# Local attention's band mask: selections on the exponentials in place of a mask matmul on the scores

### Which function is being tuned?

```python
def local_attention(q, k, v):
    b, h, n, d = q.shape
    w = n // WINDOW
    bq = q.reshape(b, h, w, WINDOW, d) * QK_SCALE
    bk = k.reshape(b, h, w, WINDOW, d)
    bv = v.reshape(b, h, w, WINDOW, d)
    bk, bv = (look_around(bk), look_around(bv))
    ...
    sim = jnp.einsum('bhwid,bhwjd->bhwij', bq, bk)
    i = bt[:, :, None]
    j = btk[:, None, :]
    mask = (i < j) | (i > j + WINDOW) | (j == -1)
    sim = jnp.where(mask, -jnp.finfo(sim.dtype).max, sim)
    attn = jax.nn.softmax(sim, axis=-1)
    out = jnp.einsum('bhwij,bhwjd->bhwid', attn, bv)
    return out.reshape(b, h, n, d)

def _layer(x, wqkv, qs, ksc, wo, lg, lb, w1, b1, w2, b2):
    h = shift_token(x)
    q, k, v = jnp.split(h @ wqkv, 3, axis=-1)
    ...
    q = l2norm(q) * qs
    k = l2norm(k) * ksc
    q, k = rotary_xpos(q, k)
    o = local_attention(q, k, v)
    ...
    x = x + o @ wo
    h = shift_token(x)
    ...
    return x
...
for l in range(DEPTH):
    x = _layer(...)
...
x = x + 0.5 * _L0_ffn_ref(_layernorm(x, axis=-1), ...)
x = x + _L0_attn_ref(_layernorm(x, axis=-1), ...)
x = x + 0.5 * _L0_ffn_ref(_layernorm(x, axis=-1), ...)
```

### What was edited?

The exponentials outside the band are set to zero by GpSimd's affine selections, after ScalarE wrote them, and the scores no longer get the band table added to them. For each pair of heads there is one selection for each block of 128 queries, over two heads. The weighing of V waits for the selections of its heads. The tile ahead of the edge tile (one in each layer of the first block, and one in the second block) keeps its mask matmul with the edge table. GpSimd's part of stage C stands in the sorted list where stage C stands.

```diff
--- before.py
+++ after.py
@@ -260,6 +260,11 @@
 
     def is_edge(n):
         return tile_of(n) == EDGE
+
+    def masked_late(n):
+
+
+        return tile_of(n) != EDGE - 1
 
 
     group_at, groups = {}, []
@@ -396,7 +401,7 @@
         work_free = [sem(f"work_free{n}") for n in range(4)]
         s_ready, s_free, st_ready, o_ready, o_free = (sem(n) for n in ("s_ready", "s_free", "st_ready", "o_ready", "o_free"))
         st_free = [sem(f"st_free{n}") for n in range(2)]
-        hi_sem, copied_sem = sem("hi_done"), sem("k_copied")
+        hi_sem, copied_sem, masked_sem = sem("hi_done"), sem("k_copied"), sem("probs_masked")
         sq_sem, ss_sem, rope_sem, qk_sem = (sem(n) for n in ("sq_done", "ss_done", "rope_sum", "qk_done"))
         mv_sem, rstd_sem, hn_sem = sem("mv_done"), sem("rstd_done"), sem("hn_done")
         act_hi_sem, act_lo_sem = sem("act_hi"), sem("act_lo")
@@ -481,6 +486,7 @@
             sq_done, rope_sum, qk_done = Events(sq_sem, halves), Events(rope_sem, halves), Events(qk_sem, halves)
             ss_done = Events(ss_sem, halves)
             hi_done = Events(hi_sem, transposed)
+            masked = Events(masked_sem, [use for use in st_uses if masked_late(use[0])])
             copied = Events(copied_sem, [use for use in transposed if use[0] == "k"])
             mv_done, rstd_done, hn_done = (Events(x, of_stage("E1")) for x in (mv_sem, rstd_sem, hn_sem))
             act_chunks = [(item[1], m) for item in plan if item[0] in ("FA", "FB") for m in CHUNKS[item[0]]]
@@ -672,7 +678,6 @@
                         a, z = j % RQ, (j + 1) % RQ
                         mine = queries_of(j)
                         nq = (mine.stop - mine.start) // P
-                        band = c["band_edge_T" if tile_of(j) == EDGE - 1 else "band_bf"]
 
                         def queries(x, h):
                             if nq == 1:
@@ -684,9 +689,12 @@
                             out = bank[:, m, mine]
                             out3 = out.rearrange("p (t q) -> p t q", t=nq)
 
-                            eng.matmul(bank[:, m, 0:mine.stop], c["ident_bf"][:, :], band[:, 0:mine.stop], start=True,
-                                       stop=False)
-                            eng.matmul(out3, kA[:, h, a, :], queries(qA, h), start=False, stop=False)
+                            if masked_late(j):
+                                eng.matmul(out3, kA[:, h, a, :], queries(qA, h), start=True, stop=False)
+                            else:
+                                eng.matmul(bank[:, m, 0:mine.stop], c["ident_bf"][:, :], c["band_edge_T"][:, 0:mine.stop],
+                                           start=True, stop=False)
+                                eng.matmul(out3, kA[:, h, a, :], queries(qA, h), start=False, stop=False)
                             last = eng.matmul(out3, kB[:, h, a, :], queries(qB, h), start=False, stop=True)
                         last.then_inc(st_ready, 1)
 
@@ -694,6 +702,8 @@
 
                         eng.wait_ge(st.freed((j, 2 * g)), st.turn((j, 2 * g)))
                         eng.wait_ge(st.freed((j, 2 * g + 1)), st.turn((j, 2 * g + 1)))
+                        if masked_late(j):
+                            eng.wait_ge(masked.semaphore, masked.value((j, 2 * g + 1)))
                         eng.wait_ge(work.freed(("qkv", j, 2)), work.turn(("qkv", j, 2)))
                         out = ov.fill(eng, (j, g))
                         for m in range(H // 2):
@@ -1142,6 +1152,16 @@
                                 eng.wait_ge(work.freed(("qkv", n, g)), work.turn(("qkv", n, g)))
                                 eng.tensor_tensor(by_cos[:, g, :], by_cos[:, g, :], by_sin[:, g, :],
                                                   ALU.add).then_inc(rope_sem, 1)
+                        if stage == "C" and masked_late(n):
+                            mine = queries_of(n)
+                            for hp in range(HP):
+                                eng.wait_ge(st.freed((n, hp)), st.turn((n, hp)))
+                                for own in range(mine.start // P, mine.stop // P):
+                                    x = probs[:, n % 2, 2 * hp:2 * hp + 2, own * P:(own + 1) * P]
+                                    sign = 1 - 2 * own
+                                    last = eng.affine_select(out=x, in_=x, compare_op=ALU.is_ge, fill=0.0, base=0,
+                                                             pattern=[[0, 2], [sign, P]], channel_multiplier=-sign)
+                                last.then_inc(masked_sem, 1)
                         if stage == "AN":
                             eng.wait_ge(ss_done.semaphore, ss_done.value((n, 1)))
                             mine = slice(normed(n)[0] * H, 2 * H)
```

### What did one profiled run look like?

One profiled execution on the slowest core, in us unless ns is written; L12 is line 12 of the kernel. 1 busy time (PEld: TensorE's weight loads), 2 busy tenths in 40 slices (PEclk: granted clock), 3 DMA queues, 4 the chain that ended last, 5 costly groups with the idle time before them and its releaser, 6 DMA issues. The chain is left out here.

```text
span 1233.8 us, 17215 instructions; the slowest of 8 cores (1207.4 to 1233.8 us)
## 1 busy us (share of the span) xinstructions
PE 944.6 (77%) x6022; PEld 795.1 (64%) x6022; DVE 675.7 (55%) x1888; ACT 507.5 (41%) x912; POOL 458.4 (37%) x529
## 2 busy tenths in 40 slices
PE   2479998899989999652588899981367878677896
PEld 1358887888888898552455555551356768566786
DVE  4756755545667463314688777023366734458542
ACT  2334453534454443211235666751134553335541
POOL 1757553545546520133320200000556412655221
PEclk9667887777888887765678999995677998888998
DMA  6300001000110000014000000007001110001000
GB/s 145 102 13 10 10 8 53 7 12 7 35 41 12 7 10 12 13 57 111 0 1 1 1 2 10 1 27 169 2 23 35 52 50 15 6 27 35 5 19 28
DMA packets 56596, 36.08 MB, mean 29 GB/s; under 512 B 31043, under 2 KB 51904, under 8 KB 56512
## 3 DMA queue, kind: packets, MB, share of 16 engines
q1 hardware_dynamic: 56512, 34.99, 10.6%
HBM read 28.62 MB, written 3.28 MB: 26 GB/s over the span
## 5 line engine op out<-in xcount | busy, mean ns | idle before, releaser
L1180 POOL TENSOR_TENSOR ffn_actT_lo<-ffn_act,ffn_actT_hi 128x256 fp32r<-128x256 f32 (+1 forms) x84 | 57.7, 691 | 167.4 <-ACT ffn_actT_hi L922 166.6
L1143 POOL TENSOR_TENSOR ffn_room<-ffn_room 128x512 f32<-128x512 f32 x53 | 67.6, 1276 | 137.6 <-DVE ffn_room L1012 137.6
L636 PE MATMUL ffn_work_ps<-ffn_hnT_hi,ffn_w_hi 128*128 128x256 f32 (+1 forms) x336 | 104.1, 311 | 10.2 <-issue 9.3
L644 PE MATMUL ffn_work_ps<-ident,ffn_qk_twice 128*128 128x128 f32 x424 | 76.3, 348 | 39.0 <-POOL ffn_qk_twice L1156 38.6
L1156 POOL TENSOR_TENSOR ffn_qk_twice<-ffn_room,ffn_inv 128x1024 f32<-128x1024 f32 x53 | 102.3, 1950 | 2.1
L637 PE MATMUL ffn_work_ps<-ffn_hnT_lo,ffn_w_hi 128*128 128x256 f32 (+1 forms) x336 | 102.6, 306 | 0.0
L638 PE MATMUL ffn_work_ps<-ffn_hnT_hi,ffn_w_lo 128*128 128x256 f32 (+1 forms) x336 | 102.3, 305 | 0.0
L1853 DVE CUSTOM_DVE_ANT_0 attn_s_ps<-attn_s_ps,attn_rough_mask 128x512 f32<-128x512 f32 (+3 forms) x160 | 91.3, 628 | 16.5 <-PE attn_s_ps L1537 16.2
L875 ACT ACTIVATE ffn_probs<-ffn_st_ps 128x512 f32<-128x512 f32 (+1 forms) x108 | 59.4, 558 | 87.9 <-PE ffn_st_ps L690 87.2
L644 PEld LDWEIGHTS ffn_work_ps<-ident,ffn_qk_twice 128*128 128x128 f32 x424 | 65.4, 181 | 46.2 <-POOL ffn_qk_twice L1156 44.8
L1083 DVE SCALAR_TENSOR_TENSOR ffn_act<-ffn_work_ps,ffn_b,ffn_act 128x256 f32<-128x256 f32 (+1 forms) x84 | 38.6, 463 | 94.5 <-PE ffn_work_ps L638 79.2
(11 more groups left out here) (205 smaller groups left out, 2752.4 us busy)
## 6 DMA issues: line engine op xcount, KB each, us to landing
ffn_staged<-in_L_ffn_wqkv SPq DMA_DIRECT2D x16, 384.0 KB, 5.3
ffn_staged<-in_L_ffn_w SPq DMA_DIRECT2D x16, 341.0 KB, 3.2
ffn_rot<-in_rope_local SPq DMA_DIRECT2D x27, 128.0 KB, 3.8
ffn_x_shift<-ffn_x_tok SPq DMA_DIRECT2D x47, 63.5 KB
ffn_staged<-in_L_ffn_wo SPq DMA_DIRECT2D x8, 256.0 KB, 4.5
ffn_staged<-in_L_ffn_w SPq DMA_DIRECT2D x4, 384.0 KB, 3.8
ffn_x_tok<-in_L_attn_x SPq DMA_DIRECT2D x8, 128.0 KB, 3.8
ffn_staged<-in_L_ffn_w SPq DMA_DIRECT2D x4, 256.0 KB, 4.0
```

Of the source, the lines that this page charges most:

```text
L636: eng.matmul(out, ahi, bhi, start=(k == 0), stop=False)
L644: last = eng.transpose(bank[0:src.shape[1], m * P:(m + 1) * P], src, c["ident"][:, :])
```

### What were the times without the change?

| | |
|---|---|
| median of 3 runs | 1225.16 us (1224.6 to 1232.05) |
| the profiled execution | 1235.59 us; span of its slowest core (core 5) 1233.8 us |
| TensorE busy | 944.6 us (77%), 6022 matmuls |
| VectorE busy | 675.7 us (55%) |
| ScalarE busy | 507.5 us (41%) |
| GpSimd busy | 458.4 us (37%), 529 instructions |
| granted TensorE clock, mean of the core | 0.813 of full speed |

### Did it help?

Run time went up by 10.4%.

The changed kernel takes 1356.73 us (median of 5 runs, 1349.1 to 1382.06) against 1225.16 us before. The ratio is 1.104, with a 95% interval of 1.093 to 1.115: 128 us more at the middle of it (0.104 x 1225).

A forecast was written before the change was run, and what follows sets the result against it. Bounds: TensorE's in-order queue in the first local block, the chain through GpSimd in the second's first layer. Losses of 22 and 20 us, 42 less 12 absorbed, gave 30 us: 1255 us, range 1231 to 1286.

The forecast's parts named there:

- 192 mask matmuls are worth 25 us at most, and some of it is gained: TensorE, 24 tiles: each removed matmul worth an estimated 0.14 us, 1.1 us a tile, about 25 us if all on the path.
- In the first block TensorE's queue is the bound: First local block: TensorE is nearly saturated, so its in-order queue sets the pace.
- A selection takes 398 ns, eight a tile: GpSimd: 398 ns per 128x256 selection, eight on 20 tiles, four on four tiles; 3.2 us a tile.
- Order, not size, is the problem: GpSimd's queue: selections stand after two rotary sums and ahead of the inverse norms; that place, not their size, costs time.
- TensorE is kept from weighing V for 3.3 us in a stage of the first block: First block: weighing V waits for four selections until 249.6; without six mask matmuls it could have started at 246.3.
- So the stage ends 2.3 us later: First block: TensorE ends the stage about 2.3 us later; about eleven overlapping tiles, 11 x 2 = 22 us.
- The norms slip by 5 us: GpSimd: the last heads' exponentials hold back norms by 5 us; exposed on four second-block tiles, 20 us.
- The first block hides the slip: First block: the norms' slip of 5 us is expected to be mostly hidden.
- 22 and 20 us in the sum: Forecast losses: 22 us from eleven overlapped first-block tiles, 20 us from four second-block tiles with the norms' slip exposed.
- Tiles without overlap come to zero: Remaining tiles, not overlapped with a later tile's norms: 1.1 us gained against a like wait, about zero.
- 12 us of the loss is absorbed by other waits: Other waits are expected to shrink and give some loss back: 42 less 12 gives 30 us.

### Why was the prediction wrong?

The forecast was slower, 1255 us (1231 to 1286); the measured time is 1356.7 us. It had the direction right, and the order of GpSimd's queue as the problem. It had the loss at 30 us; by the medians it is 131 us. What failed is the price of TensorE's wait: the forecast took only the length of the wait, and left out that the matmuls behind it run at half the clock.

**The main cause.** TensorE's queue must wait, ahead of weighing V, for selections that stand behind other work in GpSimd's queue, and GpSimd's norms must in turn wait for exponentials that stand behind that weighing. Repeated on a second chip, the change took 1.1165 times the kernel before (140 us). On that same chip, with the same selections made beside the computation, so that TensorE never waited for them, the kernel took 1.0347 times (42 us). With neither masks nor selections, on another chip, it took 1.0115 times (14 us). The rest, some 84 us if the parts add, comes with TensorE's wait: from the idle time, from the clock that falls behind it, and from what it holds up. Making the selections shorter doesn't take it away: over 8 of each 128 columns, with the mask matmuls kept, they took 30.7 us of GpSimd's time instead of 67.4 us, and the kernel still took 1.083 times the time before.

Step by step:

- *192 mask matmuls are worth 25 us at most, and some of it is gained.* This failed in its sign. Taken out alone they made the kernel 14 us slower. In the one period of the second block that was looked at, TensorE's idle time at a wait for GpSimd's doubled q and k grew from 0.96 to 1.62 us, and the second eight transposes behind it ran at 1.2 GHz, 1.97 us against 1.09 us. Why the rest of the 14 us was lost stays open.
- *In the first block TensorE's queue is the bound.* This was read from its busy share, at a clock granted at 0.81 for 430 of the block's 545 us. That busy share alone doesn't show what sets the block's end; no run tested it for this block.
- *A selection takes 398 ns, eight a tile.* Right: 414 ns, 67 us in all.
- *Order, not size, is the problem.* Right for the larger part: with the short selections 8.3% of time was lost, against 11.65% with the full ones (measured on two chips). But size isn't nothing: the selections ahead of GpSimd's norms, with no wait of TensorE, cost up to 42 us, where the forecast had 20 us for the delay of the norms.
- *TensorE is kept from weighing V for 3.3 us in a stage of the first block.* Right for the length: it is idle for 2.77 us in the same stage after the change, and for 57.9 us ahead of all weighings.
- *So the stage ends 2.3 us later.* This is the step that failed, the term of the sum that was mis-sized in the first block. The stage, from its first score matmul to the end of its last, took 6.6 us before (243.56 to 250.2) and 10.9 us after (271.3 to 282.2): 4.3 us more. The weighing itself took 3.41 us instead of 2.06 us, since after the idle time the clock was granted at 0.50. The sum was done as if matmuls kept their pace. With 22 spare matmuls in the gap the weighing's pairs took 0.22 us instead of 0.43 us, and 30 us of the loss came back (a comparison across two chips, on which the kernel before took 1198.9 and 1199.6 us).
- *The norms slip by 5 us.* In the second block they slip by 7.8 us, for the same reason, and the period between two tiles' rotary sums went from 17.1 to 26.1 us, 9 us more, not 5, in the one overlapped period that both kernels' rows give. Weighing V after all the scores took the slip down to 2.9 us and gave back 28 us, across the same two chips.
- *The first block hides the slip.* TensorE's waits for the doubled q and k there rose only from 3.6 to 7.2 us, so this held. Yet each block lost 60 us, against 22 and 20 us in the sum. That the two losses came out alike owes something to chance: on this chip the clock was granted at 0.81 in the first block before, and in part of the second block after. On the second chip, without such stretches after the change, an estimate (1333.8 us cut at the blocks' ends, the kernel before's second block and causal attention taken as on the first chip) puts the loss at 87 us in the first block and 49 us in the second.
- *Tiles without overlap come to zero.* Their waits were of the size reckoned with, 0.35 to 2.14 us ahead of the weighing. The gain of 1.1 us a tile set against them is what the kernel without mask matmuls did not show.
- *12 us of the loss is absorbed by other waits.* It was not: TensorE's wait for the row maxima, the largest in the local blocks besides that for q and k, went from 36.5 to 38.0 us, and that for q and k from 38.6 to 41.1 us.

What stays open: how the 84 us split into idle time, low clock and held-up norms. Weighing V last gave back 28 us and the spare matmuls 30 us, but the two overlap, since faster matmuls also bring the exponentials sooner, and they were not run together.

### What carries over to other kernels?

Before an operation moves to a less busy engine, write down what stands ahead of it and behind it in both in-order queues, and follow the waits round: a 1.6 us piece of work turned into 3 us of idle time on one engine and 8 us of delay on the other. Where TensorE gets a new wait of some 3 us, reckon the matmuls behind it at the low clock, not at the rate that the profile before shows: behind all 13 waits of 2.77 to 4.39 us ahead of a weighing, the clock of the next 3 us was 0.50 to 0.56. And don't book matmuls that fill time in which TensorE would wait as a gain before their removal has been measured alone: here it cost 14 us.

### What did the runs show of the hardware that I had not expected?

- Fewer matmuls made a slower kernel: 192 bf16 matmuls less, 1.0115 times the time, and a mean granted clock of 0.849 to 0.861 in place of 0.869 to 0.885. And more made a faster one: 330 spare matmuls of 128x256, 0.12 us apart, took the changed kernel from 1.1165 to 1.0916 times the time before (measured on two chips, where the kernel before took 1198.9 and 1199.6 us), with the clock up from 0.81 to 0.84.
- Idle time of 2.77 us, after a stretch at 1.00 that held one more wait of 1.64 us, was followed by 4.4 us at 0.50 (277.6 to 282.0), although TensorE was busy in all of it. In all, 0.50 was granted for 526 us of the span after the change and for 302 us before.
- A selection of 128x256 in fp32 takes 414 ns on GpSimd and one of 128x16 takes 205 ns, so that cutting a selection to a sixteenth of its size halves its time; 176 of them kept GpSimd busy for 67 us and 31 us.
